# Column attention of an axial attention and spectral mixing kernel: x transposed as 128 + 64 channels, scores two tiles at a time with 64-row products

## The chip, the cores and the metric

The kernel runs on one core of one Trainium2 chip. The time is the device time of one execution in microseconds (us), lower is better. The median of three runs of the kernel before is 161.69 us (161.34 to 162.93); its profiled execution took 161.94 us.

## What is computed

The input x is 32 x 64 x 192 (S rows, L columns, C channels). A first layer does an attention along L, tied over the rows, with a layer norm, then an attention along S for each of the 64 columns, with a second layer norm. A spectral mixing with small block-diagonal weights follows. The part that matters here is the second attention:

```python
q, k, v = qkv(out, w_col, b_col)                       # out: first layer norm's result, times g1, plus beta1
col_attn = jnp.einsum('bilhc,bjlhc->bhijl', q, k)      # 12 heads of 16 channels; i, j are the 32 rows, l the 64 columns
col_attn = jax.nn.softmax(col_attn, axis=-2)
col_out = jnp.einsum('bhijl,bjlhd->bilhd', col_attn, v).reshape(B, S, L, D)
out = _layer_norm(out + col_out, g2, beta2)
```

## The kernel before

Everything stays on chip; the five engines run programs of their own and meet at semaphores. The program of each engine is written out by hand, in order. The stages are: row attention (to about 45 us), the first layer norm with transposes of x to channels on partitions (to 57.6), the column attention (57.6 to about 112), the second norm (to 121), the spectral mixing (to the end).

**x1t** holds the normalised x with channels on partitions, as two halves of 96 channels. A row of ones under the first half carries the biases of the projections (97 rows). VectorE and ScalarE write it from PSUM with g1 and beta1 as scale and bias.

**The column attention** works on four chunks of 16 columns (512 tokens each). The list `SCHEDULE` names the order of its pieces, and TensorE, ScalarE and VectorE each walk through the same list:

- ("qk", a): queries and keys of chunk a in three products of 128 outputs over 512 tokens (k0: keys of heads 0 to 7; qk1: queries and keys of heads 8 to 11; q0: queries of heads 0 to 7). Chunk 0 is in plain f32 (L886). From chunk 1 on, inputs and weights are split into leading bits and a remainder, and a product is six passes: three pairs (small weights times leading bits, leading weights times remainder, leading times leading), each for two halves of the channels (L878). ScalarE makes the leading bits (`leading_bits`), GpSimd the remainders (L461). ScalarE copies the three results out of PSUM (k0 first).
- The sync engine then moves the keys, one transfer for each head, onto the block-diagonal tile **kx** (12 transfers a chunk, L370).
- ("v", a): values of two tiles of 128 tokens (L896); ScalarE copies them into vx in four pieces.
- ("s", a): scores of the chunk's four tiles (L919). A tile has four columns, and each column's product goes to its own 32 output partitions, so four products run side by side: queries of heads 0 to 7 against 256 columns of kx, heads 8 to 11 against 128. A tile's bank is one of three in turn. VectorE reduces the maximum and subtracts it (L1232, L1234), ScalarE takes the exponential of two tiles at once (L618), and VectorE transposes blocks of 32 (L1240).
- ("pv", a): probabilities times values (L934), with VectorE dividing by the sums (L1250, L1251), and ("pot", a): transposes back to channels (L906). x is added there: by ScalarE's copy and GpSimd's sum (L486) for five of the eight half chunks, by VectorE alone (L1224) for the last three (`SUMS_ON_DVE`).

The small results of projections, values and transposes back share three PSUM banks in turn; `ring_free` waits until the last reader of a bank is done. After the last sum TensorE transposes the sums (L941), and VectorE's statistics (L1274) begin the second norm.

## Time and profile before

| what | value |
|---|---|
| median of the runs | 161.69 us |
| profiled execution, its own time | 161.94 us |
| its span in the profile | 160.2 us |
| TensorE matmuls busy | 144.6 us (90% of the span) |
| VectorE busy | 96.1 us (60%) |
| GpSimd busy | 90.2 us (56%) |
| ScalarE busy | 76.6 us (48%) |
| chain that ended last | TensorE 64%, VectorE 14%, ScalarE 5%, GpSimd 5%, transfers 4% |

The shares are means over stages with different limits. What a change in one stage is worth is read from that stage: from what its last piece waited for. In the rows below, PE is TensorE, DVE VectorE, ACT ScalarE, POOL GpSimd and SP the sync engine, whose queue of transfers is SPq. L919 is line 919 of the kernel before. A plain f32 product appears as two passes, so two rows of MATMUL stand for one product in the code.

### The profile page before, as it was taken

The page shows a single profiled execution, that of the slowest core. Times are in us where ns is not written, and L with a number is a line of the kernel's source. Part 1 is how long each engine was busy: PE and PEld are TensorE (multiplying, and loading weights), DVE is VectorE, ACT ScalarE, POOL GpSimd, SP SyncE. Part 2 cuts the span into 40 slices and gives each one's busy share as a digit, 9 for nine tenths or more (in the row PEclk, how much of TensorE's full clock was granted, in tenths as well). Part 3 has the DMA queues.
Part 4 walks back from the last instruction along what each step waited for, and adds up shares of the span by engine and source line. Part 5 has one row for each costly group of instructions (what it writes and reads, how often), then busy time and mean ns, then how long its engine had stood idle before and what let it go on. Part 6 is the DMA issues. An engine that isn't in the chain of part 4 may idle for free.

```text
span 160.2 us, 3860 instructions
## 1 busy us (share of the span) xinstructions
PE 144.6 (90%) x1556; PEld 104.4 (65%) x1556; DVE 96.1 (60%) x253; ACT 76.6 (48%) x151; POOL 90.2 (56%) x84
## 2 busy tenths in 40 slices
PE   6899999999797779999999999965789999999892
PEld 2472225388795435877868798854688889578760
DVE  1000646246589850029398298989798936864883
ACT  3023231104329953595936849781199823543600
POOL 8999944888534879560140930019879999500000
PEclk9999999999999999999999999999999999999999
DMA  5999860000000001222121220000000000000047
GB/s 132 306 360 322 205 162 31 1 4 0 0 0 2 2 0 29 49 57 52 45 45 33 49 45 14 4 0 4 0 2 4 0 0 0 0 4 0 0 150 243
DMA packets 9519, 9.44 MB, mean 59 GB/s; under 512 B 2071, under 2 KB 7373, under 8 KB 9502
## 3 DMA queue, kind: packets, MB, share of 16 engines
q1 hardware_dynamic: 8814, 7.86, 17.5%
q10 hardware_dynamic: 688, 1.34, 2.7%
q8 instruction: 12, 0.20, 0.5%
q14 instruction: 5, 0.04, 0.1%
HBM read 6.05 MB, written 1.57 MB: 48 GB/s over the span
## 4 chain that ended last, share of the span: by engine, by line
PE 64%; DVE 14%; ACT 5%; POOL 5%; DMA 4%; issue 3%; SPq 1%; POOLq 0%; DVEq 0%
PE bank L878 7%; PE bank L754 7%; PE bank L919 5%; PE bank L721 5%; PE bank L896 4%; PE bank L980 4%; PE bank L764 4%; PE bank L784 4%; PE bank L886 3%; PE bank L1090 3%; DMA arena<-x_t_dram 3%; PE bank L726 3%; PE bank L1010 3%; PE bank L1040 2%; PE bank L998 2%
## 5 line engine op out<-in xcount | busy, mean ns | idle before, releaser
L525 ACT ACTIVATE vx<-bank 32x384 f32<-32x384 f32 (+4 forms) x43 | 20.2, 479 | 11.3 <-PE bank L721 9.5
L1132 DVE TENSOR_SCALAR arena<-bank,row_bias,parity 128x512 f32<-128x512 f32 x12 | 9.2, 806 | 22.1 <-PE bank L764 16.8
L1232 DVE TENSOR_REDUCE w_row_v<-bank 128x12 f32<-128x384 f32 x16 | 8.8, 550 | 16.8 <-PE bank L919 16.8
L486 POOL TENSOR_TENSOR arena<-arena,x1t 96x512 f32<-96x512 f32 x5 | 7.7, 1548 | 14.0 <-ACT arena L525 13.6
L461 POOL TENSOR_TENSOR act_split<-x1t,act_split 97x512 fp32r<-97x512 f32 (+1 forms) x6 | 7.6, 1270 | 11.1 <-ACT act_split L525 10.8
L878 PE MATMUL bank<-act_split,table_split 97*128 97x512 f32 (+1 forms) x54 | 13.7, 406 | 0.0
L525 ACT ACTIVATE arena<-bank 128x512 f32<-128x512 f32 (+1 forms) x17 | 9.6, 595 | 6.3 <-PE bank L878 2.8
L919 PE MATMUL bank<-kx,arena 128*32 128x256 f32 (+1 forms) x256 | 11.9, 328 | 0.6 <-DMA kx<-arena 0.4
L878 PEld LDWEIGHTS bank<-act_split,table_split 97*128 97x128 f32 (+1 forms) x54 | 10.1, 190 | 3.0 <-issue 0.6
L896 PE MATMUL bank<-w_v,x1t 97*128 97x192 f32 (+1 forms) x64 | 11.5, 329 | 0.0
L754 PE MATMUL bank<-arena,w_row_qk 128*32 128x512 f32 x96 | 11.1, 596 | 0.0
L618 ACT ACTIVATE arena<-arena 128x768 f32<-128x768 f32 x8 | 6.8, 846 | 8.8 <-DVE arena L1234 8.8
L896 PEld LDWEIGHTS bank<-w_v,x1t 97*128 97x128 f32 (+1 forms) x64 | 10.5, 189 | 0.4
L538 ACT ACTIVATE arena<-bank,row_bias 128x512 f32<-128x512 f32 x6 | 4.1, 687 | 13.7 <-PE bank L764 8.3
L919 PEld LDWEIGHTS bank<-kx,arena 128*32 128x32 f32 x256 | 7.4, 109 | 4.9 <-DVE arena L1234 1.2
L393 POOL MEMSET kx<- 128x12288 f32 x1 | 10.3, 10345 | 0.1
L631 ACT ACTIVATE arena<-bank,shift,rstd 128x192 f32<-128x192 f32 x16 | 6.9, 509 | 6.1 <-DVE shift L1122 6.0
L445 POOL TENSOR_TENSOR rstd<-var_eps,power 128x2 f32<-128x2 f32 x8 | 5.6, 694 | 7.0 <-DVE var_eps L1119 6.7
L1234 DVE TENSOR_TENSOR arena<-bank,w_row_v 128x384 f32<-128x384 f32 x16 | 8.9, 558 | 0.5
L962 PE MATMUL bank<-w_fwd,arena 128*112 128x102 f32 x64 | 7.3, 268 | 1.6 <-ACT arena L631 1.5
L721 PE MATMUL bank<-w_row_v,arena 128*128 128x192 f32 x32 | 7.8, 383 | 0.6 <-DMA arena<-x_t_dram 0.6
L962 PEld LDWEIGHTS bank<-w_fwd,arena 128*112 128x112 f32 x64 | 6.7, 177 | 2.3 <-issue 1.7
(131 smaller groups left out, 328.1 us busy)
## 6 DMA issues: line engine op xcount, KB each, us to landing
x_nat<-x_nat_dram SPq DMA_DIRECT2D x4, 384.0 KB, 8.1
kx<-arena SPq DMA_DIRECT2D x48, 32.0 KB, 1.9
out_dram<-arena SPq DMA_DIRECT2D x8, 192.0 KB, 2.0
arena<-x_t_dram ACTq DMA_DIRECT2D x2, 512.0 KB, 7.1
arena<-x_t_dram SPq DMA_DIRECT2D x2, 512.0 KB, 8.5
w_row_qk<-w_row_qk_dram ACTq DMA_DIRECT2D x1, 288.0 KB, 6.7
w_qk<-w_qk_dram SPq DMA_DIRECT2D x1, 288.0 KB
mix_in<-mix_in_dram SPq DMA_DIRECT2D x1, 224.0 KB, 12.2
```

The source lines that it names most:

```text
L393: pool.memset(kx[:, :, :, :, :], 0.0).then_inc(kx_zero, 1)
L486: pool.tensor_tensor(y2, y2, xv, ALU.add).then_inc(y2_pool, 1)
L525: return act.activation(o, i, ACT.Copy)
L721: return pe.matmul(place(half), r["xt"][:, 0, t * 128:(t + 1) * 128], w_row_v[:, 0, :], start=wide_first, stop=not wide_first)
L754: mm = pe.matmul(banks[which][32 * g:32 * g + 32, :], w_row_qk[:, w0:w0 + 32], r["xt"][:, 0, g * TOK:(g + 1) * TOK], start=wide_first, sto ...
L878: mm = pe.matmul(pb[ring_bank["qk", 3 * a + j]][:, :], w[0:CH + 1 - ct, ct, w0:w0 + 128], x_split[0:CH + 1 - ct, i, ct, :], start=(k == 0) ...
L896: mm = pe.matmul(pb[ring_bank["v", a]][:, i * C:(i + 1) * C], x1t[0:kk, ct, t * 128:(t + 1) * 128], w_v[0:kk, ct, :], start=(ct == 0), sto ...
L919: mm = pe.matmul(pb[3 + t % 3][32 * l4:32 * l4 + 32, h0 * S:h1 * S], src[:, a % 2, l * S:(l + 1) * S], kx[:, a % 2, h0:h1, l, :], start=Tr ...
L962: mm = pe.matmul(lpb[2 * u + ct][0:CG, j * 6 * KW:(j + 1) * 6 * KW], z2[:, 4 * u + j, 2 * ct:2 * ct + 2, :].rearrange("p q c -> p (q c)")[ ...
L1132: o = dve.tensor_scalar(r["k"][:, p, par, :], pb[(2 * p + 1) % 6][:, :], row_bias[:, PAIRS + p:PAIRS + p + 1], parity[:, par:par + 1], ALU ...
L1232: dve.tensor_reduce(cmax[:, t, :], sc, AX.X, ALU.max).then_inc(cmax_dve, 1)
L1234: dve.tensor_tensor(heads(cl["sc"][:, a % 2, t % 4, :]), sc, wide(t), ALU.subtract).then_inc(cs_sub, 1)
```

## The change

**Layout.** x1t holds channels 0 to 127 on 128 partitions (slot 0) and channels 128 to 191 on 64 (slot 1). The 64 rows of slot 1 are copied onto partitions 64 to 127 by four new transfers, one a chunk, which the sync engine issues ahead of the keys:

```diff
+            sp.wait_ge(x1_act, NCH + 1)
+            sp.wait_ge(x1_dve, NCH - 1)
+            for a in range(NCH):
+                n = slice(a * TOK, (a + 1) * TOK)
+                sp.dma_start(x1t[64:128, 1, n], x1t[0:64, 1, n]).then_inc(ld_twice[a], 16)
             sp.wait_ge(kx_zero, 1)
             for a in range(NCH):
                 sp.wait_ge(cq_act, 3 * a + 1)
```

**Projections.** The row of ones is gone. A split product takes five passes: the lower 64 rows of slot 1 hold the leading bits, the upper 64 the remainder, so that one pass does both against the leading weights. Chunk 0's three narrow f32 products have 64 rows, and the last uses the other row half than the one before it. Biases of queries and keys go into ScalarE's copies, and the bias of the values into the sums.

```diff
-                            parts = [(w, i, ct) for w, i in ((w_lo, 0), (w_hi, 1), (w_hi, 0)) for ct in range(2)]
...
+                        parts = [(w_lo[:, 0, w], x_split[:, 0, 0, :]), (w_lo[:, 1, w], x_split[:, 0, 1, :]),
+                                 (w_hi[:, 0, w], x_split[:, 1, 0, :]), (w_hi[:, 0, w], x_split[:, 0, 0, :]),
+                                 (w_hi[:, 1, w], x_split[:, 0, 1, :])]
...
             def leading_bits(a):
 
                 n = slice(a * TOK, (a + 1) * TOK)
-                for ct in range(2):
-                    k = slice(0, CH + 1 - ct)
-                    o = copy(x_split[k, 0, ct, :], x1t[k, ct, n])
-                o.then_inc(x1_hi, 1)
+                copy(x_split[:, 0, 0, :], x1t[:, 0, n])
+                act.wait_ge(ld_twice[a], 16)
+                copy(x_split[:, 0, 1, :], x1t[:, 1, n]).then_inc(x1_hi, 1)
...
-                        copy(dst[:, a % 2, :], pb[ring_bank["qk", 3 * a + j]][:, :]).then_inc(cq_act, 1)
+                        act.activation(dst[:, a % 2, :], pb[ring_bank["qk", 3 * a + j]][:, :], ACT.Identity,
+                                       bias=one[:, ONE_QK + 2 - j:ONE_QK + 3 - j]).then_inc(cq_act, 1)
```

**Scores.** ("s", a) is now half a chunk: two tiles, t and t + 1. The keys of heads 0 to 3 and 8 to 11 lie on kx's upper 64 partitions, those of heads 4 to 7 on the lower. Four heads with 64 rows make 128 columns. Tile t's heads 4 to 7 (lower rows) alternate with tile t + 1's heads 8 to 11 (upper rows); tile t + 1's heads 4 to 7 use all 128 rows. Before the alternating part TensorE waits for tile t's own upper products (`cs_upper`).

```diff
+                    upper, lower = slice(0, 64), slice(64, 128)
+                    if t >= 3:
+                        pe.wait_ge(cs_sub, t - 2)
+                    four_heads(t, cl["q0"], 0, upper)
+                    four_heads(t, cl["qk1"], 8, upper).then_inc(cs_upper, 1)
+                    if t + 1 >= 3:
+                        pe.wait_ge(cs_sub, t - 1)
+                    four_heads(t + 1, cl["q0"], 0, upper)
+                    pe.wait_ge(cs_upper, a + 1)
+                    for l4 in range(4):
+                        four_heads(t + 1, cl["qk1"], 8, upper, (l4,))
+                        mm = four_heads(t, cl["q0"], 4, lower, (l4,))
+                    mm.then_inc(cs_mm, 1)
+                    four_heads(t + 1, cl["q0"], 4, slice(0, 128)).then_inc(cs_mm, 1)
```

**Order.** The list changes with it; "s" now counts halves (the first lines of each):

```diff
-        SCHEDULE = [("qk", 0), ("qk", 1), ("v", 0), ("v", 1), ("s", 0), ("qk", 2), ("v", 2), ("pv", 0), ("s", 1),
+        SCHEDULE = [("qk", 0), ("v", 0), ("qk", 1), ("v", 1), ("s", 0), ("v", 2), ("s", 1), ("qk", 2), ("s", 2),
```

Before, the list ended with ("s", 3), ("pv", 2), ("v", 7), ("pot", 1), ("pv", 3), ("pot", 2), ("pot", 3). It now goes on from the line shown with ("v", 3), ("s", 3), ("pv", 0), ("qk", 3), ("s", 4), ("v", 4), ("s", 5), ("pv", 1), ("v", 5), ("v", 6) and ends with ("s", 6), ("pot", 0), ("s", 7), ("pv", 2), ("pot", 1), ("v", 7), ("pot", 2), ("pv", 3), ("pot", 3).

The transposes back come in the order slot 1, slot 0, and the products with the values begin with the upper heads, whose channels slot 1 needs. For VectorE's three half chunks GpSimd writes x plus the bias of the values ahead of time. The upper 64 rows of the sums' slot 1 are filled with zeros, and the sums are transposed with 128 rows.

The order of instructions shows it at three places. First ScalarE, from the last x1t copies (L567 before, L579 after) to the first projections' copies into the arena (k0, qk1, q0). Before:

```order
L567 ACTIVATE x1t<-bank,cols 96x64x8 [waits x1_mm] x3
L525 ACTIVATE act_split<-x1t 97x512 [waits x1_act,x1_dve,x1_ones]
L525 ACTIVATE act_split<-x1t 96x512
L525 ACTIVATE arena<-bank 128x512 [waits cq_mm] x6
L525 ACTIVATE act_split<-x1t 97x512 [waits cq_mm]
L525 ACTIVATE act_split<-x1t 96x512
```

After, at the same place:

```order
L579 ACTIVATE x1t<-bank,one 128x64x8 [waits x1_mm] x3
L536 ACTIVATE act_split<-x1t 128x512 [waits x1_act,x1_dve]
L536 ACTIVATE act_split<-x1t 128x512 [waits ld_twice1]
L607 ACTIVATE arena<-bank,one 128x512 [waits cq_mm] x3
L536 ACTIVATE vx<-bank 32x2x12x16 [waits cv_mm,vx_zero]
L536 ACTIVATE vx<-bank 32x2x12x16 x3
L607 ACTIVATE arena<-bank,one 128x512 [waits cq_mm] x3
```

A wait for the second new transfer stands between the two copies of leading bits, ahead of the first key copy, and the first values' copies stand between the two projections.

Second TensorE, from the values of tiles 2 and 3 (L896, L919 after) through the first scores (L919, L943 after); ld_kx0 is the first chunk's keys. Before:

```order
L896 MATMUL bank<-w_v,x1t 128x192 x3
L919 MATMUL bank<-kx,arena 32x256 [waits ld_kx0,cq_act]
L919 MATMUL bank<-kx,arena 32x256 x3
L919 MATMUL bank<-kx,arena 32x128 x4
L919 MATMUL bank<-kx,arena 32x256 x4
L919 MATMUL bank<-kx,arena 32x128 x4
L919 MATMUL bank<-kx,arena 32x256 x4
L919 MATMUL bank<-kx,arena 32x128 x4
L919 MATMUL bank<-kx,arena 32x256 [waits cs_sub]
L919 MATMUL bank<-kx,arena 32x256 x3
L919 MATMUL bank<-kx,arena 32x128 x4
L878 MATMUL bank<-act_split,table_split 128x512 [waits cq_act,x1_lo]
```

After:

```order
L919 MATMUL bank<-w_v,x1t 128x192 x3
L943 MATMUL bank<-kx,arena 32x128 [waits ld_kx0,cq_act]
L943 MATMUL bank<-kx,arena 32x128 x11
L943 MATMUL bank<-kx,arena 32x128 [waits cs_upper]
L943 MATMUL bank<-kx,arena 32x128 x11
L919 MATMUL bank<-w_v,x1t 128x192 [waits ld_twice1,cq_act]
L919 MATMUL bank<-w_v,x1t 128x192 x3
L943 MATMUL bank<-kx,arena 32x128 x8
L943 MATMUL bank<-kx,arena 32x128 [waits cs_sub]
L943 MATMUL bank<-kx,arena 32x128 x3
L943 MATMUL bank<-kx,arena 32x128 [waits cs_upper]
L943 MATMUL bank<-kx,arena 32x128 x11
```

Four tiles in one go have become two visits of two tiles, with values between them and one more wait in each.

Third VectorE, from the last chunk's block transposes to the statistics: the divisions of chunks 2 and 3 (RECIPROCAL and TENSOR_TENSOR) and the three sums with x (L1224, L1266 after). Before:

```order
L1240 STREAM_TRANSPOSE arena<-arena 128x768 [waits cs_exp]
L1250 RECIPROCAL w_row_v<-bank 128x24 [waits cpv_mm,pot_mm]
L1251 TENSOR_TENSOR arena<-bank,w_row_v 128x6x4x16 [waits chain]
L1250 RECIPROCAL w_row_v<-bank 128x24 [waits cpv_mm]
L1251 TENSOR_TENSOR arena<-bank,w_row_v 128x6x4x16 [waits chain]
L1250 RECIPROCAL w_row_v<-bank 128x24 [waits cpv_mm,pot_mm]
L1251 TENSOR_TENSOR arena<-bank,w_row_v 128x6x4x16 [waits chain]
L1250 RECIPROCAL w_row_v<-bank 128x24 [waits cpv_mm]
L1251 TENSOR_TENSOR arena<-bank,w_row_v 128x6x4x16 [waits chain]
L1224 TENSOR_TENSOR arena<-bank,x1t 96x32x16 [waits pot_mm] x3
L1274 BN_STATS stats<-bank 128x6 [waits y2_mm,prep]
```

After:

```order
L1286 STREAM_TRANSPOSE arena<-arena 128x768 [waits cs_exp]
L1296 RECIPROCAL w_row_v<-bank 128x24 [waits cpv_mm,pot_mm]
L1297 TENSOR_TENSOR arena<-bank,w_row_v 128x6x4x16 [waits chain]
L1296 RECIPROCAL w_row_v<-bank 128x24 [waits cpv_mm]
L1297 TENSOR_TENSOR arena<-bank,w_row_v 128x6x4x16 [waits chain]
L1266 TENSOR_TENSOR arena<-bank,arena 128x32x16 [waits pot_mm,x1_vb]
L1296 RECIPROCAL w_row_v<-bank 128x24 [waits cpv_mm,pot_mm]
L1297 TENSOR_TENSOR arena<-bank,w_row_v 128x6x4x16 [waits chain]
L1296 RECIPROCAL w_row_v<-bank 128x24 [waits cpv_mm]
L1297 TENSOR_TENSOR arena<-bank,w_row_v 128x6x4x16 [waits chain]
L1266 TENSOR_TENSOR arena<-bank,arena 64x32x16 [waits pot_mm,x1_vb]
L1266 TENSOR_TENSOR arena<-bank,arena 128x32x16 [waits pot_mm,x1_vb]
```

The first of the three sums stands between the two chunks' divisions now.

## Rows read from the trace of the kernel before

**Rows 1.** Busy time by stage: stretch, length, then each engine's busy us (instructions), clock.
```profile
83.40:98.50 15.10, 15.10 (x222) 12.74 (x218) 11.41 (x21) 10.20 (x18) 5.39 (x6) 1.00 0.16 37
```
**Rows 2.** Chain of waits, column attention: start us, length us, what.
```profile
57.59 5.43 PE bank L886 x12
...
68.12 1.95 DMA kx<-arena
...
73.17 4.39 PE bank L878 x18
77.57 1.31 PE bank L896 x8
...
82.61 0.86 PE bank L919 x16
...
87.86 0.88 PE bank L906 x8
```
**Rows 3.** Timeline, 54 to 75 us: start us, length us, engine, line, operation.
```profile
56.16 2.24 DVE L1212 TENSOR_SCALAR x1t<-bank,cols 96x512 f32<-96x512 f32 x3
...
58.48 1.15 ACT L525 ACTIVATE act_split<-x1t 97x512 fp32r<-97x512 f32 x2 [0.95 <-DVE x1t L1212]
...
59.62 0.60 ACT L525 ACTIVATE arena<-bank 128x512 f32<-128x512 f32 x1
59.77 2.61 POOL L461 TENSOR_TENSOR act_split<-x1t,act_split 97x512 fp32r<-97x512 f32 x2 [0.59 <-ACT act_split L525]
...
60.30 14.72 SPq L370 DMA_DIRECT2D kx<-arena  x22
```
**Rows 4.** Timeline of TensorE, scores; in brackets the idle time before and its releaser.
```profile
70.20 2.98 PE L919 MATMUL bank<-kx,arena 128*32 128x256 f32 x64 [0.36 <-DMA kx<-arena]
...
80.26 2.13 PE L919 MATMUL bank<-kx,arena 128*32 128x256 f32 x48
...
98.52 2.99 PE L919 MATMUL bank<-kx,arena 128*32 128x256 f32 x64
```
**Rows 5.** Timeline of VectorE, last chunk, divisions and sums.
```profile
99.45 0.56 DVE L1232 TENSOR_REDUCE w_row_v<-bank 128x12 f32<-128x384 f32 x1 [0.67 <-PE bank L919]
...
103.69 1.97 DVE L1240 STREAM_TRANSPOSE arena<-arena 128x768 f32<-128x768 f32 x2
...
107.78 0.31 DVE L1250 RECIPROCAL w_row_v<-bank 128x24 f32<-128x24 f32 x1 [0.53 <-PE bank L934]
...
109.41 2.93 DVE L1224 TENSOR_TENSOR arena<-bank,x1t 96x512 f32<-96x512 f32 x3
```
**Rows 6.** Timeline, 112 to 115 us: GpSimd's last sum, first statistics.
```profile
110.66 1.50 POOL L486 TENSOR_TENSOR arena<-arena,x1t 96x512 f32<-96x512 f32 x1
...
113.03 0.89 DVE L1274 BATCH_NORM_STATS2 stats<-bank 128x6 f32<-128x192 f32 x3 [0.69 <-PE bank L941]
```
**Rows 7.** Transfers by line: KB each, median us from issue to landing.
```profile
kx<-arena SPq DMA_DIRECT2D x48, 32.0 KB, 1.9
...
w_row_v<-w_row_v_dram SPq DMA_DIRECT2D x1, 192.0 KB, 2.5
```
**Rows 8.** Groups by line: count, busy us, mean ns of one, idle before.
```profile
L525 ACT ACTIVATE arena<-bank 128x512 f32<-128x512 f32 (+1 forms) x17 | 9.6, 595 | 6.3 <-PE bank L878 2.8 <-PE bank L886 2.2 <-PE bank L906 1.2
...
L618 ACT ACTIVATE arena<-arena 128x768 f32<-128x768 f32 x8 | 6.8, 846 | 8.8 <-DVE arena L1234 8.8
...
L538 ACT ACTIVATE arena<-bank,row_bias 128x512 f32<-128x512 f32 x6 | 4.1, 687 | 13.7 <-PE bank L764 8.3 <-PE bank L754 5.4
```
**Rows 9.** Chain of waits, row projections (L764: 64 rows, L754: 128 rows).
```profile
14.42 1.88 PE bank L764 x32
16.30 3.57 PE bank L754 x32
```
**Rows 10.** Timeline of TensorE, its first matmuls.
```profile
1.44 3.78 PE L801 MATMUL bank<-arena 128*128 128x512 f32 x4 [1.44 <-DVE arena L1125]
```
**Rows 11.** Granted clock of TensorE in 40 slices of the span (page), tenths.
```profile
PEclk9999999999999999999999999999999999999999
```

More of the change, by code:

```diff
@@ L882, in _ @@
-                        for ct in range(2):
-                            if (j, ct) == (0, 1):
-                                pe.wait_ge(x1_dve, NCH - 1)
-                            kk = CH + 1 - ct
-                            mm = pe.matmul(pb[ring_bank["qk", 3 * a + j]][:, :], w_qk[0:kk, ct, w0:w0 + 128],
-                                           x1t[0:kk, ct, n], start=(ct == 0), stop=(ct == 1))
+                        w = slice(128 * (2 - j), 128 * (3 - j))
+                        parts = [(w_lo[:, 0, w], x_split[:, 0, 0, :]), (w_lo[:, 1, w], x_split[:, 0, 1, :]),
+                                 (w_hi[:, 0, w], x_split[:, 1, 0, :]), (w_hi[:, 0, w], x_split[:, 0, 0, :]),
+                                 (w_hi[:, 1, w], x_split[:, 0, 1, :])]
@@ L888, in _ @@
+                        for k, (weights, x) in enumerate(parts):
+                            mm = pe.matmul(pb[ring_bank["qk", 3 * a + j]][:, :], weights, x, start=(k == 0), stop=(k == 4))
                         mm.then_inc(cq_mm, 1)
@@ new lines, in _, with four_heads @@
+                    if a % 2 == 0:
+                        pe.wait_ge(cq_act, 3 * chunk + 3)
+                        pe.wait_ge(ld_kx[chunk], 16 * HEADS)
+                    def four_heads(t, src, h0, rows, places=range(4)):
+                        for l4 in places:
+                            l = (4 * t + l4) % LCH
+                            mm = pe.matmul(pb[3 + t % 3][32 * l4:32 * l4 + 32, h0 * S:(h0 + 4) * S],
+                                           src[rows, chunk % 2, l * S:(l + 1) * S],
+                                           kx[rows, chunk % 2, h0:h0 + 4, l, :], start=True, stop=True)
+                        return mm
@@ L1228, in _ @@
                     heads = lambda v: v.rearrange("p (h j) -> p h j", j=S)
-                    for t in range(4 * a, 4 * a + 4):
+                    chunk = a // 2
+                    for t in range(2 * a, 2 * a + 2):
                         dve.wait_ge(cs_mm, t + 1)
```

229 lines of the change are left out of this document (119 added, 110 removed).

## The prediction

> **What bounds the kernel now.** I read the chain of waits first, then the busy time by stage, then the timeline of the column attention (57.6 to 113 us), the stage that the change rewrites. There TensorE has hardly a gap: in the 15.10 us ahead of the last chunk's scores it is busy for 15.10 [rows 1]. A matmul saved there is time saved, as long as nothing else becomes late. Three things stand close behind, and the reader should see them before the sum. First, the keys: each chunk's keys go through 12 small transfers, issued one by one by the sync engine, for the first chunk from 60.30 until the last transfer runs at 68.12, so 0.65 us an issue, and 1.95 us later the last has landed [rows 2, 3]. The first scores start at 70.20, 9.98 us after the key copy ended at 59.62 + 0.60 = 60.22, and TensorE stood idle 0.36 us for them [rows 3, 4]. Second, VectorE: from the first reduction of the last chunk's scores (99.45) to the end of the last sum (109.41 + 2.93 = 112.34) it works through 12.89 us with one gap of 0.53 [rows 5]. The second norm's statistics begin at 113.03 [rows 6]. Third, GpSimd, whose last sum ends at 112.16 [rows 6]. So VectorE and GpSimd end the stage, and VectorE's run starts when the last chunk's scores come.
>
> **The new transfers in front of the first scores.** The 64-channel half of x is doubled onto the upper 64 partitions by four new transfers, and these stand ahead of all key transfers on the sync engine. They wait for VectorE's third x1t piece, which ended at 56.16 + 2.24 = 58.40 [rows 3]. At 0.65 us an issue the second is out at about 59.7. Its landing (128 KB) isn't in the trace; 32 KB took 1.9 and 192 KB from memory 2.5 us [rows 7], so I take 2.3 and keep both as bounds: it has landed at 62.05. This is the step to watch, since in ScalarE's order the narrow leading-bits copy, which waits for that transfer, stands ahead of the key copy. Queued behind the wait are all three copies of the first projection, and for those wait the sync engine's key transfers and the bank of the first values; GpSimd's remainders wait for the narrow copy itself. Before, ScalarE did its two leading-bits copies in 1.15 us from 58.48 and the key copy from 59.62 [rows 3]. Now the narrow copy ends at 62.65, and the key copy, which also adds a bias now (0.69 instead of 0.60 us, like the row stage's copies with a bias [rows 8]), at 63.35: 3.1 us later than 60.22. The sync engine is through with the repeats by 61.05, so the copy is what comes last. The same 9.98 us put the first scores at 73.3 instead of 70.20.
>
> TensorE can't fill that. Its first projection falls from six f32 products to five places, since two narrow ones on different row halves go side by side: 5/6 of 5.43 is 4.5 us, to 62.1 [rows 2]. The first values wait for a bank until 63.4 and take 1.35, as 8 passes did [rows 2]. The second projection waits for GpSimd's remainders, 62.65 + 2.61 = 65.3 [rows 3], and takes 15 instead of 18 passes of 0.244 us [rows 2], to 69.0; the next values end at 70.4. Then come 2.9 us of nothing. The 0.9 and 0.73 us saved on TensorE up to here are therefore worth nothing: the chain through copies and key transfers covers them, and without that chain they would count in full.
>
> **From the first to the last chunk's scores.** Before, this took 98.52 − 70.20 = 28.32 us [rows 4]. Removed: in two projections 18 passes become 15, 6 × 0.244 = 1.47 us. Moved: the first transposes back (0.88 us [rows 2]) now follow the seventh half. The scores: a chunk took 73.17 − 70.20 = 2.97 us [rows 2, 4], so two products 1.49. Each product is three blocks of 128 columns, and three products (48 passes) took 2.13 us, so a block 0.237 [rows 4]. Two products now need five blocks in place of six, 1.18 us. To this come a change of the array's tiles inside every half (64x32 to 128x32) and a wait of TensorE for its own earlier products, which the trace doesn't show. For the change of tiles there are two rows: one product alone took 0.86 us against 0.71 when the next projection's other tiles followed [rows 2], 0.15; in the row stage 32 passes on 64 rows and 32 on 128 rows follow each other without a gap [rows 9], so nearly nothing. I take 0.15, since that row is of the same products, and 0.07 for the own wait: 1.40 a half, 0.09 less than before, 0.54 in six. But six visits to the scores replace three, at 0.15 in and 0.15 out: +0.9. Sum: 28.32 − 1.47 − 0.88 − 0.54 + 0.9 = 26.3, so the seventh half begins at 99.6 where the last chunk began at 98.52.
>
> The Trainium skill (TensorEngine Tiling (Array Packing), Key Properties) says that a change of the tiling mode drains the array. By that rule each of the 12 changes counted here has its price, and without it the stretch would come out 1.8 us shorter, the sum at 162.3. The row of 0.86 us agrees with the rule, the row stage's rows don't show it.
>
> **The end.** A half's first product is finished in the fourth of its five blocks: 4 × 0.237 + 0.15 for the own wait and eight tiles' starts + 0.25 = 1.35 us after the start, against 99.45 − 98.52 = 0.93 [rows 4, 5]. VectorE starts its run at 100.95, 1.5 us late. Its work is as before, 12.89 − 0.53 = 12.36 us. Its waits: it is through with the seventh half (two products at 1.06) at 103.05, while the eighth begins at 99.6 + 1.40 + 0.30 + 0.88 = 102.2 and shows its first product at 103.55: 0.5 us. The transposes back of chunk 2 now stand between chunk 2's division and chunk 3's on VectorE, and can only end behind the former: four passes at 0.11 and the release, 0.7 us, in place of the old 0.53 [rows 2, 5]. So 100.95 + 12.36 + 0.5 + 0.7 = 114.5, and with 0.7 to the statistics, as before, and 0.1 for transposes 128 instead of 96 wide, 115.3 against 113.03: +2.3.
> GpSimd doesn't end it. Its first sum follows ScalarE's exponential of the seventh half (103.05 + 0.85 [rows 8]) and a copy of 0.69, and five at 1.5 [rows 6] end near 112.3. Its new fill and its three sums of a bias lie between two chunks' remainders, where it had nothing to do; uncovered, each would cost up to 1.5. After 113 us the program is the same and moves as a whole.
>
> Against the profiled run's own 161.94 us that makes 164.3. The median of the runs is 0.25 us under that run, so 164.1.
>
> **Rivals.**
> 1. *No change, 161.4.* The halves pack without loss. The row stage's 32 wide passes in 3.57 us [rows 9] are eight rounds of 512 columns, so 0.22 a block; five are 1.1 us a half, with nothing for tiles and own wait. Six halves are 1.8 and the visits 0.9 us shorter, of which the key transfers let 2.1 through (the second chunk's land at 63.4 + 24 × 0.65 + 2.1 = 81.1, and TensorE would be there at 80.9). The first product comes 0.25 sooner, the eighth half's wait shrinks to 0.15: 2.7 less than forecast. For it speaks that no gap shows between the row stage's two kinds of tiles, against it the row of 0.86 us and the 0.237 of this stage. It decides from about 1.3 us a half, where the result is within 1%.
> 2. *Faster, 159.2.* That, and repeats that land at once, so that only the four issues (to 61.05) hold the keys: 2.2 us less. No transfer in the trace lands under 1.9 us.
> 3. *Slower still, 165.7.* TensorE comes out of the 2.9 us pause at half rate. At the kernel's start four passes of 512 columns took 3.78 us, 0.95 each [rows 10], against 0.45 in the first projection (12 in 5.43 [rows 2]); the granted clock stands at 9 tenths or more, the upper of its levels (2.4 GHz), in every slice [rows 11], so the slow start isn't seen there. If, say, 3.2 us of work ran so, it would cost 1.6. Against it: no pause in this stage was that long before, so no row tests it. The Trainium skill (TensorE: Matmul & The Clock Gate, Why this matters for your kernels) warns of idle gaps between bursts of matmuls, as the clock falls to its lower level.
> 4. *Slower still, 166.0.* The change doesn't do what it says: upper and lower rows don't run side by side. A half then has six blocks, eight times 0.24 more. Against it: in the row stage the 32 passes on half rows took 1.88, half of the wide ones' 3.57 [rows 9].
>
> **How the numbers follow.** About 1% is what a measurement of this kernel can tell from no change: 160.07 to 163.31. Chances: forecast 0.60, rivals 0.18, 0.06, 0.09 and 0.07 in their order. Of the forecast's cases 0.04 fall within 1%, by the early landing and cheaper visits. So faster 0.06, same 0.22, slower 0.72. The range runs from rival 1 to rival 4, 161.2 to 166.0, and leaves out rival 2 and the outer parts of rivals 1, 3 and 4. The forecast's own range is 163.0 to 165.4, by the landing (−0.35 to +0.2) and the visits (−0.9 to +0.9).
>
> **What would show it.** Right: ScalarE idle before the narrow copy until about 62, released by the new transfer; first scores at 73.3 after a pause of some 3 us; a half at 1.4 us; the seventh near 99.6; VectorE's last sum ending near 114.5; statistics from 115.3, and all after it moved by the same 2.3 us. Wrong: first scores before 72, halves under 1.3 us, or VectorE's last sum before 113.

## The result and the profile after

The changed kernel takes 165.91 us (median of four, 164.7 to 166.4), the kernel before, run beside it, 161.51. The ratio is 1.022, interval 1.018 to 1.026: slower. In this ratio and all later ones, executions more than 1.5% above their kernel's fastest are left out. The profiled execution took 166.40 us, 4.46 more than that of before. Of these, 0.83 lie ahead of the column stage, whose first projection starts at 58.42 and not at 57.59; the execution's first loads were late, and in the kernels below this start lies anywhere from 56.6 to 58.2 (but for one that lengthens the stage ahead). From the first statistics to the end of the span both take 47.1 us. So 3.60 us were lost between: the statistics begin 59.04 us after the first projection's start (117.46 − 58.42), before 55.44. From here on, times "from the start" count from that projection.

The first scores in the timeline of the changed kernel, as in [rows 3, 4]:

```profile
62.28 0.63 ACT L536 ACTIVATE act_split<-x1t 128x512 fp32r<-128x512 f32 x1 [2.40 <-DMA x1t<-x1t]
62.82 2.05 ACT L607 ACTIVATE arena<-bank,one 128x512 f32<-128x512 f32 x3
63.56 12.58 SPq L376 DMA_DIRECT2D kx<-arena  x18
73.84 1.53 PE L943 MATMUL bank<-kx,arena 64*32 64x128 f32 x48 [3.12 <-DMA kx<-arena]
```

ScalarE stands 2.40 us for a new transfer, the key copies follow, the first key is issued at 63.56 (5.14 from the start, before 2.71), and the first scores come 15.42 from the start, for 12.61, after a pause of 3.12 us.

Busy time by stretch (length, then busy us and instructions of TensorE, its weight loads, VectorE, ScalarE, GpSimd, then the granted clock), and what TensorE did in it, scores L943 and values L919:

```profile
70.00:74.00 4.00, 0.88 (x13) 0.61 (x15) 0.00 (x0) 2.99 (x7) 2.52 (x2) 1.00 0.23 54
74.00:80.00 6.00, 6.00 (x105) 4.41 (x97) 2.42 (x5) 2.51 (x5) 5.78 (x3) 0.72 0.23 51
80.00:100.00 20.00, 19.62 (x434) 15.42 (x435) 15.75 (x29) 12.29 (x22) 6.99 (x8) 1.00 0.18 41
```
```profile
75.30 2.76 PE L919 MATMUL bank<-w_v,x1t 128*128 128x192 f32 x8
77.99 1.97 PE L943 MATMUL bank<-kx,arena 64*32 64x128 f32 x48
83.53 1.54 PE L943 MATMUL bank<-kx,arena 64*32 64x128 f32 x48
...
93.45 1.53 PE L943 MATMUL bank<-kx,arena 64*32 64x128 f32 x48 [0.38 <-issue]
...
102.38 1.53 PE L943 MATMUL bank<-kx,arena 64*32 64x128 f32 x48 [0.22 <-issue]
```

Behind the pause the granted clock is 0.72 in the mean of 6 us, so part of it ran at the lower level (1.2 GHz of 2.4): 0.28 of 6 us, 1.7 us of full speed, are missing. The first half still takes 1.53 us; then values take 2.76 us and a half 1.97, where the next ones take 1.57 and 1.54. Later halves wait 0.38 and 0.22 us for something that the row calls "issue". The sync engine's queue tells what. First the kernel before, all its key transfers; then the changed one, before and behind 82 us; then what the queue waited for (total, times, longest):

```profile
60.30 35.73 SPq L370 DMA_DIRECT2D kx<-arena  x48
```
```profile
63.56 16.37 SPq L376 DMA_DIRECT2D kx<-arena  x24
...
83.54 17.39 SPq L376 DMA_DIRECT2D kx<-arena  x24
```
```profile
SPq L376 <- ACT arena L607: 3.8, 2, 3.5
```

48 issues of about 0.7 us in the mean stand one behind the other for nearly the whole stage. In the kernel before the last one ended at 96.03, and the last chunk's scores followed 2.49 us later, when TensorE was there. In the changed kernel it ended at 100.93 and the seventh half followed 1.45 us later. The queue had also stood 3.5 us for the third chunk's keys: their copy on ScalarE comes, in the list's order, behind the exponential of the second half, and that half was late.

VectorE's run at the end, as in [rows 5, 6]:

```profile
103.66 0.56 DVE L1275 TENSOR_REDUCE w_row_v<-bank 128x12 f32<-128x384 f32 x1 [0.28 <-PE bank L943]
...
106.12 0.56 DVE L1275 TENSOR_REDUCE w_row_v<-bank 128x12 f32<-128x384 f32 x1 [0.26 <-PE bank L943]
...
112.70 0.69 DVE L1266 TENSOR_TENSOR arena<-bank,arena 128x512 f32<-128x512 f32 x1 [0.89 <-PE bank L929]
...
116.17 0.69 DVE L1266 TENSOR_TENSOR arena<-bank,arena 128x512 f32<-128x512 f32 x1 [0.15 <-PE bank L929]
```

From the seventh half to the statistics it is 15.08 us, before 14.51 from the last chunk's scores.

### The profile page after: what moved, and what is told of

It reads as the page before. It is cut to its first block, busy times and chain, and to the rows that moved or that the text cites. A ratio compares the mean times of both kernels' runs of the same rounds, so it can differ in the third digit from the quotient of the medians.

```text
span 164.6 us, 4118 instructions
## 1 busy us (share of the span) xinstructions
PE 146.6 (89%) x1675; PEld 104.2 (63%) x1675; DVE 95.4 (58%) x253; ACT 77.8 (47%) x151; POOL 96.9 (59%) x89
## 3 DMA queue, kind: packets, MB, share of 16 engines
HBM read 6.20 MB, written 1.57 MB: 47 GB/s over the span
## 4 chain that ended last, share of the span: by engine, by line
PE 64%; DVE 15%; DMA 6%; POOL 5%; issue 4%; ACT 3%; SPq 1%; POOLq 0%; DVEq 0%
PE bank L943 7%; PE bank L910 7%; PE bank L765 7%; PE bank L919 5%; PE bank L732 5%; PE bank L1020 4%; PE bank L775 4%; DMA arena<-x_t_dram 3%; PE bank L795 3%; PE bank L1130 3%; PE bank L737 3%; PE bank L1050 2%; PE bank L1080 2%; PE bank L1038 2%; PE bank L973 2%
## 5 line engine op out<-in xcount | busy, mean ns | idle before, releaser
L943 PE MATMUL bank<-kx,arena 64*32 64x128 f32 (+1 forms) x384 | 12.7, 284 | 3.7 <-DMA kx<-arena 3.1
L497 POOL TENSOR_TENSOR arena<-arena,x1t 64x512 f32<-64x512 f32 (+1 forms) x5 | 7.7, 1535 | 12.2 <-ACT arena L636 11.9
L943 PEld LDWEIGHTS bank<-kx,arena 64*32 64x32 f32 (+1 forms) x384 | 7.9, 109 | 8.8 <-issue 6.3
L919 PE MATMUL bank<-w_v,x1t 128*128 128x192 f32 x64 | 13.3, 358 | 0.0
L919 PEld LDWEIGHTS bank<-w_v,x1t 128*128 128x128 f32 x64 | 11.3, 204 | 1.6 <-ACT arena L607 0.8
L910 PE MATMUL bank<-act_split,table_split 128*128 128x512 f32 x45 | 11.1, 398 | 0.6 <-POOL act_split L467 0.6
L910 PEld LDWEIGHTS bank<-act_split,table_split 128*128 128x128 f32 x45 | 8.2, 188 | 2.8 <-POOL act_split L467 0.9
L465 POOL TENSOR_TENSOR act_split<-x1t,act_split 128x512 fp32r<-128x512 f32 x3 | 3.8, 1267 | 10.0 <-ACT act_split L536 10.0
L607 ACT ACTIVATE arena<-bank,one 128x512 f32<-128x512 f32 x12 | 7.9, 685 | 1.9 <-PE bank L910 1.7
L732 PEld LDWEIGHTS bank<-w_row_v,arena 128*128 128x128 f32 x32 | 6.0, 222 | 4.1 <-issue 4.1
```

The costliest lines, as they stand in the source:

```text
L497: pool.tensor_tensor(y2, y2, xv, ALU.add).then_inc(y2_pool, 1)
L607: act.activation(dst[:, a % 2, :], pb[ring_bank["qk", 3 * a + j]][:, :], ACT.Identity, bias=one[:, ONE_QK + 2 - j:ONE_QK + 3 - j]).then_in ...
L732: return pe.matmul(place(half), r["xt"][:, 0, t * 128:(t + 1) * 128], w_row_v[:, 0, :], start=wide_first, stop=not wide_first)
L910: mm = pe.matmul(pb[ring_bank["qk", 3 * a + j]][:, :], weights, x, start=(k == 0), stop=(k == 4))
L919: mm = pe.matmul(pb[ring_bank["v", a]][:, i * C:(i + 1) * C], x1t[:, slot, t * 128:(t + 1) * 128], w_v[:, slot, :], start=(slot == 0), sto ...
L943: mm = pe.matmul(pb[3 + t % 3][32 * l4:32 * l4 + 32, h0 * S:(h0 + 4) * S], src[rows, chunk % 2, l * S:(l + 1) * S], kx[rows, chunk % 2, h0 ...
```

## The experiments

All profiled executions in one table; first scores, seventh half (before: last chunk's scores) and statistics from the start, and the ratio of the times to those of the kernel before, run beside each (its medians lay between 161.5 and 162.4). The three places are read from one profiled execution each and are not exact: the changed kernel, e1_busy, e4_full_rows and e7_layout have the same program on ScalarE and the sync engine up to the first key transfers, and first scores at 14.95 to 15.42; e5_best, e8_tail and the three last kernels have one program up to the first scores, and these at 12.23 to 13.26.

| kernel | first scores | seventh half | statistics | median us | ratio, interval |
|---|---|---|---|---|---|
| before | 12.61 | 40.93 | 55.44 | | 1 |
| changed | 15.42 | 43.96 | 59.04 | 165.91 | 1.022 (1.018 to 1.026) |
| e1_busy | 15.05 | 41.70 | 56.76 | 164.22 | 1.012 (1.005 to 1.019) |
| e2_keys_first | 13.36 | 40.35 | 55.43 | 161.80 | 0.995 (0.992 to 0.999) |
| e3_no_repeats | 12.06 | 38.70 | 53.79 | 164.42 | 1.013 (1.008 to 1.019) |
| e4_full_rows | 14.95 | 42.62 | 57.36 | 163.26 | 1.005 (1.001 to 1.010) |
| e5_best | 12.51 | 39.65 | 54.40 | 161.33 | 0.994 (0.990 to 0.998) |
| e6_halves | 12.37 | 42.09 | 56.98 | 165.09 | 1.015 (1.011 to 1.020) |
| e7_layout | 15.20 | 43.31 | 58.46 | 164.30 | 1.013 (1.009 to 1.017) |
| e8_tail | 13.26 | 40.35 | 56.82 | 163.00 | 1.003 (0.998 to 1.008) |
| e9_order | 12.60 | 40.22 | 55.40 | 162.31 | 1.003 (0.999 to 1.007) |
| e10_packed | 12.23 | 40.53 | 55.60 | 162.74 | 1.004 (0.998 to 1.010) |
| e11_rows64 | 12.53 | 40.97 | 56.87 | 163.24 | 1.006 (1.002 to 1.010) |
| e12_two_queues | 12.93 | 39.10 | 53.84 | 160.12 | 0.986 (0.982 to 0.991) |

### e1_busy: the pause filled

```diff
+                    if a == 0:
+                        keep_busy(pb[7], 6)
                     if a % 2 == 0:
                         pe.wait_ge(cq_act, 3 * chunk + 3)
```

> The changed kernel with six extra products of 256 columns on TensorE (as the two keep_busy places have them, into a bank that nobody reads then) between v1 and the wait for the key transfers: the pause of 3.1 us ahead of the first scores becomes work, and nothing else moves. Theory A, the clock fell because TensorE stood still: first scores where they were (15.4 us after the start of the column stage), the stretch of the first half and v2 shows a granted clock of 1.00, v2 takes 1.5 us for 2.7, the second half 1.5 for 1.9, and the kernel is 1.5 to 1.8 us faster than the changed kernel: 164.2 (ratio to the kernel before 1.012 to 1.018). Theory B, v2 and the second half were slow for another reason (their inputs, or GpSimd and the transfers beside them): no change, 165.9 (1.022).

```profile
72.62 1.53 PE L945 MATMUL bank<-kx,arena 64*32 64x128 f32 x48
74.08 1.57 PE L919 MATMUL bank<-w_v,x1t 128*128 128x192 f32 x8
75.57 1.54 PE L945 MATMUL bank<-kx,arena 64*32 64x128 f32 x48
```

Theory A. The first scores come as late as before the edit, the clock stays at 1.00, and values and second half (the rows) take their normal time. From the first scores to the seventh half it is 26.65 us and not 28.54.

### e2_keys_first: one copy moved on ScalarE

```diff
                     for j, dst in enumerate((cl["k0"], cl["qk1"], cl["q0"])):
...
+                        if (a, j) == (0, 0):
+                            leading_bits_narrow(1)
```

> The changed kernel with one instruction of ScalarE moved: the copy of the leading bits of the narrow slot, which waits for the second repeat transfer, stands behind the first key copy and no longer ahead of it. Theory A, the late start comes from the key copy that stands behind that wait: the first key copy ends at about 61.3 us and not at 63.5, the key transfers then start right behind the four repeats on the queue (61.8 for 63.6), the first scores come 1.7 us earlier (13.7 us after the start of the column stage), the pause ahead of them is 1.4 us, and the kernel is 1.7 us faster, 164.2, and up to 3.4 us (162.5) if the shorter pause also leaves the clock alone. Theory B, the four transfers on the queue are what delays the keys, and the copy hides behind them: first scores within 0.3 us of where they were, 165.6 to 165.9.

```profile
60.16 0.69 ACT L613 ACTIVATE arena<-bank,one 128x512 f32<-128x512 f32 x1 [0.76 <-PE bank L898]
61.39 14.75 SPq L376 DMA_DIRECT2D kx<-arena  x22
61.80 0.63 ACT L536 ACTIVATE act_split<-x1t 128x512 fp32r<-128x512 f32 x1 [0.95 <-DMA x1t<-x1t]
71.31 1.53 PE L951 MATMUL bank<-kx,arena 64*32 64x128 f32 x48 [1.07 <-DMA kx<-arena]
```

Theory A, with its second part: the key copy runs before the narrow leading bits, the first scores come 2.06 us earlier from the start, and the pause of 1.07 us leaves the clock at 1.00. One instruction's place was worth 2.7% (1.022 to 0.995).

### e3_no_repeats: the rows doubled by TensorE

```diff
                         mm = pe.transpose(x1_bank(u // 2, ct)[0:n, cols4], x_nat[:, t, SLOT[ct]], ident[:, :])
+                        if ct == 1:
+                            mm = pe.matmul(x1_bank(u // 2, ct)[n:128, cols4], x_nat[:, t, SLOT[ct]], ident[:, :],
+                                           start=True, stop=True)
```

> The changed kernel with the repeated rows of the narrow slot written by TensorE: a second product with the identity beside each of the 16 transposes puts them on rows 64 to 127 of the same bank, the copies out of the bank take 128 rows for 64, and the four repeat transfers and all waits on them are gone. Theory A, the front costs 2.8 us through these transfers and 1.7 us through the clock behind the pause: first scores 12.5 to 13.0 us after the start of the column stage, pause 0.5 us or less, no stretch under a clock of 1.00, and the 16 products cost under 0.5 us of the transposes' stage: 161.4 to 162.0 us, the kernel before within 0.3%. Theory B, the rest of the change (halves, more visits) costs on its own: first scores early, and still 163 or more.

Theory A's time is missed, and theory B's "163 or more" holds as a number only: the cost lies elsewhere. The column stage does what theory A says (first scores 12.06, statistics 53.79 from its start, the shortest stage of all kernels here), but it starts at 61.44: TensorE had no room in the stage ahead. The 16 products, two passes each, take 0.36 us from the start of one to what follows, 5.8 us in all, and from the first transpose of x to the first projection it is 13.25 us for 9.00 in the changed kernel:

```profile
56.19 0.43 PE L865 MATMUL bank<-ident,x_nat 128*64 128x128 f32 x2
56.55 0.30 PE L863 MATMUL bank<-ident,x_nat 128*64 128x128 f32 x1
...
61.44 1.12 PE L881 MATMUL bank<-x1t,w_qk 128*128 128x512 f32 x2
```

### e4_full_rows: the old products in the new order

> The changed kernel, its order and its layout, with the scores' products of the kernel before (8 heads and 4 heads over all 128 rows, per tile). Theory A, a half saves almost nothing: 1.49 us per half for 1.47, eight halves 0.2 us in all, so 165.8 to 166.2. Theory B, the packed products gain what they leave out (one sixth of the columns, 0.25 us a half) and the time of the chain hides it in visits: 2 us slower, 168.

Both missed: it was faster. The profiled execution still had the pause (2.65 us) and a clock of 0.72 behind it, but later halves take 1.51 us for 1.54, none waits, and VectorE gets the seventh half's first tile 0.92 us after its start and not 1.28; the statistics follow the seventh half by 14.74 us for 15.08:

```profile
99.79 1.51 PE L946 MATMUL bank<-kx,arena 128*32 128x256 f32 x32
```
```profile
100.71 0.56 DVE L1263 TENSOR_REDUCE w_row_v<-bank 128x12 f32<-128x384 f32 x1
```

Most timed executions had a mean clock of 0.993 or more, the profiled one 0.989, so part of the 2.6 us to the changed kernel is the clock. Packing alone is measured by the next pairs.

### e6_halves and e10_packed against e5_best: the packing alone

e6_halves puts the change's products into the kernel before, pair by pair. e5_best is the changed kernel with three edits; e10_packed has the first two of them only:

```diff
+            for a in range(2):
+                repeat(a)
...
+                if a < 2:
+                    repeat(2 + a)
```
```diff
+                        if (a, j) == (0, 0):
+                            leading_bits_narrow(1)
```
```diff
+                        for src, h0, h1 in ((cl["q0"], 0, 8), (cl["qk1"], 8, 12)):
+                            for l4 in range(4):
```

> The packed scores alone: the kernel before with its order and its layout, and the products of 64 rows in the change's sequence for its scores, pair of tiles by pair of tiles. Theory A, the packing saves next to nothing (a stretch of four tiles 2.94 us for 2.99) and hands VectorE the first tile of a pair 0.4 us later: 162.3 to 162.9 us where the kernel before has 162.3. Theory B, the packing is worth the columns that it leaves out, one sixth: 0.5 us a stretch, 1.5 us on the three stretches ahead of the tail: 160.8.

> The changed kernel with three edits together: the first key copy ahead of the narrow leading bits (as in e2_keys_first), the repeat transfers of the third and fourth stretch behind the keys of the first and second, so that only two stand ahead of the first key transfer, and the scores over full rows (as in e4_full_rows). Theory A, front, clock and packing are three costs that add: the first scores 12.9 us after the start of the column stage (13.4 in e2_keys_first), a pause of 0.6 us and a granted clock of 1.00, the stretch from the first to the seventh half 26.1 us (e4_full_rows had 27.7, of which 1.6 was the clock), the last sum 53.2 us after the start of the stage: 160.2 us where the kernel before has 162.3, a ratio of 0.987. Theory B, the gain of the full rows only filled time that the late start had left: as e2_keys_first, 161.8 (0.995).

> e5_best with the packed products in place of the full rows, so that the packing is measured with no pause of TensorE ahead of it. Theory A, the packing loses: halves of 1.47 us for 1.44, the first tile of a half handed over 0.4 us later, and 1 us or more later at the last sum than e5_best (53.1 us after the start of the column stage): 162.3 to 163 us (1.000 to 1.005). Theory B, what the packing lost in the other comparisons was the clock: within 0.3% of e5_best, 161.3 (0.994).

The packing loses, in e6_halves more than either theory said. Four tiles there (timeline of TensorE) last 3.41 us from their first product to the next projection's (69.08 to 72.49), for 2.91 in the kernel before:

```profile
69.08 2.10 PE L917 MATMUL bank<-kx,arena 64*32 64x128 f32 x64
71.56 1.00 PE L917 MATMUL bank<-kx,arena 64*32 64x128 f32 x32 [0.38 <-DVE arena L1248]
```

The pair hands its first tile over late, VectorE empties the bank late, and with three banks TensorE waits 0.38 us in every chunk. A low clock behind the stage's last pause (0.50 from 115 to 120 us) adds 1.0 us behind the statistics in this profile (48.15 us to the end for 47.12). How much of the ratio that is stays open, as the kernel before, too, has a mean clock of 0.99 or less in 25 of the 31 timed executions beside it.

e10_packed lies 1.2 us behind e5_best at the statistics and 1% by the ratios, as theory A says. But of the 1.2 us only 0.3 stand behind the seventh half (15.07 us to the statistics for 14.75), where VectorE gets a half's first tile later (1.27 us after the seventh half's start, 0.92 in e4_full_rows). The other 0.9 us are the queue's: in both kernels the third chunk's first key is issued 20.3 us from the start, and the last 24 issues then take 18.74 us in e10_packed for 17.88 (rows below). An issue mostly takes 0.59 us, one every 0.63, but three to five of a kernel's 48 take 0.9 to 1.9 us. No run here shows why, so whether the packing has a part in the 0.9 us isn't shown.

e5_best fell short of its 0.987. Its first scores came 0.4 us earlier than expected, but before the fifth half TensorE waited. The timelines of TensorE, ScalarE and the sync engine:

```profile
89.07 1.51 PE L959 MATMUL bank<-kx,arena 128*32 128x256 f32 x32 [0.84 <-ACT arena L618]
```
```profile
77.65 1.84 ACT L618 ACTIVATE arena<-bank,one 128x512 f32<-128x512 f32 x3
```
```profile
78.36 17.88 SPq L379 DMA_DIRECT2D kx<-arena  x24
```

The first row names a copy of ScalarE. But the three copies of this chunk's queries and keys had ended at 79.49 (77.65 + 1.84), and its 12 keys were issued behind the first of them.

And e10_packed has its first scores 1.13 us earlier than e2_keys_first, and its seventh half no earlier (40.53 for 40.35). Its second chunk's scores and its last chunk's both waited, and both start 1.47 and 1.48 us after the end of their chunk's last issue, 67.89 + 8.16 = 76.05 and 76.93 + 18.74 = 95.67:

```profile
67.89 8.16 SPq L379 DMA_DIRECT2D kx<-arena  x12
...
76.93 18.74 SPq L379 DMA_DIRECT2D kx<-arena  x24
```
```profile
77.52 1.53 PE L956 MATMUL bank<-kx,arena 64*32 64x128 f32 x48 [0.54 <-ACT arena L618]
...
97.15 1.53 PE L956 MATMUL bank<-kx,arena 64*32 64x128 f32 x48 [1.41 <-issue]
```

In the changed kernel, e1_busy, e2_keys_first, e5_best and e8_tail the seventh half, too, starts 1.45 to 1.47 us after the last issue, though their first halves lie up to 2.9 us apart. That pointed to the queue.

### e12_two_queues: eight issues moved to ScalarE

```diff
-                for h in range(HEADS):
+                for h in range(HEADS if a < 2 else 8):
...
+                    if a >= 2:
+                        act.wait_ge(cq_act, 3 * a + 2)
+                        for h in range(8, HEADS):
...
+                            act.dma_start(kx[p:p + DH, a % 2, h, :, :], src.rearrange("p (l j) -> p l j", j=S))\
+                               .then_inc(ld_kx[a], 16)
```

> e5_best with eight of the 48 key transfers issued by ScalarE and not by SP: heads 8 to 11 of the third and the fourth stretch, behind the leading bits of the next one and behind the last key copies. Theory A, the queue on SP sets the second half of the column stage: its 52 transfers follow each other without a gap at 0.68 to 0.75 us each, and the fifth and the seventh half start when the last key of their stretch has landed, however early the first half was. Then the wait of 0.84 us ahead of the fifth half goes, the seventh half starts 38.8 us after the start of the column stage (39.65 in e5_best), the statistics 53.6 us after it (54.4), and the kernel takes 160.4 us where the kernel before has 162.2, a ratio of 0.989. Theory B, the wait ahead of the fifth half is ScalarE's last copy of queries, as the row names it, and the issues on ScalarE push that copy back: 0.3 to 1 us later than e5_best.

Theory A, and the fastest version: 160.12 us, 1.4% under the kernel before (its interval and that of e5_best, 0.982 to 0.991 and 0.990 to 0.998, just touch). In the profiles 1.6 us lie ahead of the statistics (53.84 for 55.44). Timelines of TensorE and ScalarE:

```profile
88.75 1.51 PE L966 MATMUL bank<-kx,arena 128*32 128x256 f32 x32
```
```profile
83.68 0.85 ACT L649 ACTIVATE arena<-arena 128x768 f32<-128x768 f32 x1 [2.56 <-issue]
...
88.85 0.69 ACT L618 ACTIVATE arena<-bank,one 128x512 f32<-128x512 f32 x1 [0.30 <-PE bank L930]
88.86 2.52 ACTq L630 DMA_DIRECT2D kx<-arena  x4
```

The fifth half starts without a wait, and ahead of the copy (88.85) that the row of e5_best had named: that copy belongs to the next chunk. The stretch to the seventh half shrinks from 27.14 to 26.17 us. ScalarE pays for its issues with 2.56 us at a place where TensorE doesn't wait for it. The Trainium skill (DMA: Bandwidth & Descriptors, Issuing engines are not separate DMA queues) says that transfers started by several engines share the same DMA engines, so that only the time to start them is saved, usually little. Here that time was what bounded: 48 issues, 35.73 us in the kernel before.

### e7_layout and e9_order: the other two parts alone

e7_layout is e4_full_rows with the old order of the list, e9_order the kernel before with the new one.

> The layout alone: the changed kernel with the full-row scores and the order of the kernel before (both halves of a stretch one after the other), the copies and transfers of the change as they are. Theory A, the loss is in the layout's transfers and the order has no great part in it: first scores 2.4 to 2.8 us later than in the kernel before, a stretch under a low clock behind them that costs 1.6 us, and against it the queries and keys in 15 products for 18 (0.7 us a visit) and the sums on VectorE (0.3 us each): 163.5 to 165 us where the kernel before has 162.3. Theory B, the order costs, and the layout pays for its transfers: 161.5 to 162.5.

> The order alone: the kernel before with its layout and its full-row scores, in the order of the change (scores by halves, the transposes of the third stretch ahead of the last product with the values). Theory A, the order is a gain that the other two parts hide: VectorE has work from the first half on, the sums at the end do not wait 2 us for GpSimd, and no pause above 1.1 us is left on TensorE behind the scores: first scores as before (12.6 us after the start of the column stage), the statistics 1 us or more earlier than the 55.4 us of the kernel before, 160.5 to 161.5 us for 162.3. Theory B, the gain of the order belongs to the layout (its narrow slot goes first through the transposes): within 0.3% of the kernel before.

The layout alone costs 1.3%, most of it at its transfers: first scores 15.20 from the start, after a pause of 1.59 us that left the clock at 1.00, so theory A without its second term. A low clock came only at the stage's end (0.83 in the mean from 110 to 120 us), behind a pause of 1.96 us. The order alone is worth nothing (theory B). Its seventh half comes 0.7 us earlier, and its way to the statistics is 0.7 longer.

### e8_tail: the last list entries exchanged

```diff
-                    ("pot", 2), ("pv", 3),
+                    ("pv", 3), ("pot", 2),
```

> e5_best with two entries of the order exchanged at its end: the last product with the values stands ahead of the transposes of the third stretch, so that VectorE divides twice before the sum n=5. Theory A, VectorE waits for the transposes between its divisions (0.89 us before the sum n=5, 0.2 behind it): the last sum starts 12.6 us after the seventh half, for 13.4, and the kernel is 0.8 us faster than e5_best, 159.4 (0.982). Theory B, the wait only moves to the transposes of the last stretch: within 0.3 us of e5_best.

Both missed: 2.4 us more than e5_best from the start to the statistics. Of these, 0.7 stand ahead of the exchanged entries, in a part that is the same in both kernels (seventh half at 40.35 for 39.65); behind it are 16.47 us for 14.75. Timeline of TensorE, then a stretch with its granted clock, then e5_best's row for the same product:

```profile
108.00 2.15 PE L974 MATMUL bank<-vx,arena 128*32 128x68 f32 x96 [2.16 <-issue]
110.08 3.02 PE L942 MATMUL bank<-ident,arena 128*64 128x128 f32 x16
113.65 3.73 PE L982 MATMUL bank<-ident,arena 128*128 128x128 f32 x32 [0.56 <-POOL arena L502]
```
```profile
110.00:120.00 10.00, 8.49 (x69) 7.55 (x63) 7.92 (x40) 3.51 (x8) 6.46 (x9) 0.88 0.01 2
```
```profile
107.53 1.63 PE L974 MATMUL bank<-vx,arena 128*32 128x68 f32 x96
```

The transposes of the third chunk also feed the sum n=4, which goes through ScalarE and GpSimd. Behind the product with the values it ends last, and the sums' transposes wait for GpSimd. TensorE stands 2.16 us where it had made these transposes, and behind this pause part of its work runs at the lower clock: the product with the values takes 2.15 us for 1.63, and 0.12 of the 10 us shown, 1.2 us of full speed, are missing. So part of the 1.72 us in this profile is the clock. The exchange seems to lose without it, too: three timed executions with a mean clock of 0.999 or more took 161.8, 162.1 and 162.9 us, where the median of e5_best is 161.33.

### e11_rows64: no change of tiles inside a half

```diff
-                    four_heads(t + 1, cl["q0"], 4, slice(0, 128)).then_inc(cs_mm, 1)
+                    pe.wait_ge(cs_upper, 2 * a + 2)
+                    four_heads(t + 1, cl["q0"], 4, lower).then_inc(cs_mm, 1)
```

> e10_packed with the last four products of a half over the 64 rows that they need, and not over all 128, behind a wait for the products that write the same bank. Theory A, a half loses its gain at the change between products of 64 and of 128 rows (one into it, one out of it): a half takes 1.30 us or less for 1.47, and the kernel is 1 us or more faster than e10_packed. Theory B, the half is bound by how fast products follow each other, 24 of them for 16: 1.43 to 1.50 us, no change against e10_packed.

Both missed: a half became longer, 1.70 us by its row for 1.54. The starts of the single products in the two traces (the fourth half of each) show where. Four products of a kind start together, and the next four 0.11 us later; a block is two such steps, 0.22 us.

| step from one four to the next | e10_packed | e11_rows64 |
|---|---|---|
| within a kind | 0.11 us | 0.11 us |
| behind the wait ahead of the alternating part | 0.16 us | 0.14 us |
| into the last four (128 rows; 64 rows behind the second wait) | 0.25 us | 0.43 us |

So the change of tiles costs 0.14 us. The first wait costs 0.05 us or less, as a whole block was issued behind the products that it waits for; the second wait, for products issued just before, costs 0.32 us. Taking out the change gained less than the wait cost, and nothing was won.

## Why the prediction was right in one part and wrong in another

The direction, the place and the first cause were right; the sum was short by 2.1 us against the profiled execution (164.3 for 166.40): +0.83 the late start, −0.3 the front, +2.2 the middle, −0.6 the end. The median, 165.91 us, lies 0.1 us inside the stated range, whose upper end was the price of rival 4, a mechanism that fell; the forecast's own range, 163.0 to 165.4, is missed. That the range holds the time is in part luck.

**The transfers in front of the first scores** went as forecast: the narrow copy released by the new transfer at 62.28, first scores +2.81 us for +3.1, a pause of 3.12 for 2.9. e2_keys_first shows that the copy's place in ScalarE's order was the larger cause, 2.06 of the 2.81 us. The four issues are most likely the rest: with two of them moved behind the first keys, too, the first scores are back at 12.23 (e10_packed) and 12.51 (e5_best).

**The stretch to the seventh half** is the step that failed: "26.3", measured 28.54. Two things were missing. The clock: rival 3, given 0.09, came on top of the forecast; e1_busy prices it at 1.9 us of this stretch (1.6 forecast), the clock's row at 1.7. The argument against it, that no row tests such a pause, was no evidence. The Trainium skill (TensorE: Matmul & The Clock Gate, Why this matters for your kernels) warns of just that, and the 0.72 agrees. And the waits for keys, put at nothing: 0.38 and 0.22 us. The sum over TensorE's work was nearly right, as the stretch is 26.65 with the clock held. "1.40 a half" stands: 1.35 to 1.47 us from a half's first product to what follows, 1.47 where other tiles follow. Its terms, too: 0.14 for the change of tiles (0.15 forecast), 0.05 for the own wait (0.07), and a block of 0.22 for 0.237, which had been read from the length of a row and so counts the end of its last product. But what set the end of the stretch was not TensorE alone: the row of the key issues [rows 3] was carried only to the second chunk. Carried on, 48 issues make 36 us in the kernel before, 1 us short of being the bound. Where all 48 are on the sync engine, it is 34.0 to 36.2 us from the first issue to the end of the last, and 37.4 in the changed kernel, so a late first key is a late seventh half, whatever TensorE saves.

**The end**: 15.08 us from the seventh half to the statistics, 15.7 forecast. First product after 1.28 (1.35), eighth half 0.26 (0.5), sum n=5 0.89 (0.7). The mis-sized term is the sums: taken as before, 0.98 each, they take 0.69. Their second operand, prepared by GpSimd, no longer lies in strides in x1t; that this is the reason wasn't tested alone. GpSimd did not end the stage, as said.

**Rivals 1 and 2** fell: the packing gains nothing in the changed kernel and loses alone (e6_halves, e10_packed). **Rival 4** fell, though 1.47 us alone wouldn't tell, as the six blocks of full rows take 1.32 to 1.44. The starts tell: the alternating part's 16 rows of MATMUL start within 0.18 us (81.20 to 81.39 in e10_packed), two blocks one behind the other within 0.35 (80.71 to 81.06). So upper and lower rows do run side by side, and the change of tiles and the wait eat the block that is saved.

## What to carry to other kernels

Follow every queue of small transfers to its last entry, not to its first: a run of issues that fills a stage is an engine like any other, and the length of an issue times their number is a bound. Put a copy that feeds such a queue ahead of any copy that waits for something new, and fill or avoid pauses of TensorE of 2 us and more. Fewer columns in a product are worth nothing where they come with a change of tiles, waits for the engine's own results and a later hand-over to the next engine. And before a loss is put down to an edit, look whether it lies behind the edit, and at which clock.

## What the runs showed of the hardware

The lower clock came behind pauses of 3.12 and 2.65 us at the first scores, not behind 1.59 us or less there. Behind 2.65 us it may not come each time: the profile of e4_full_rows has a mean clock of 0.989, most of its timed executions 0.993 or more; their pauses are not on record. At the end of the stage it came in e6_halves, e7_layout and e8_tail behind pauses of 1.97, 1.96 and 2.16 us, while the profile of the kernel before, with a pause of 1.95 us, shows 1.00. So near 2 us either can happen. Beside e6_halves, 25 of 31 timed executions of the kernel before have a mean clock of 0.99 or less and 6 of 0.998 or more, as its profile; where in the kernel the clock was low in the 25 is not on record. Most executions of e5_best and all of e12_two_queues have 0.993 or more, so part of their lead may be the clock.

TensorE's change from products of 64 rows to products of 128 rows cost 0.14 us. A wait for its own products cost 0.05 us a block later and 0.32 us right behind them.

An issue of 32 KB takes about as long on ScalarE (4 in 2.52 us) as on SP, and it stops the engine's own work. On SP it mostly took 0.59 us, and three to five of 48 took 0.9 to 1.9. A row's releaser named the wrong event twice (0.84 and 0.54 us "for ScalarE"): the wait was for the last key transfer.
